# Rebuilding the prologue of a fused adaLN block: another order of the V pass, a cheaper modulation sum, and the first projections moved into it

### What does this kernel compute?

```python
mod = (silu(c) @ w_mod).reshape(1, 6, 1, -1)          # c: 1x512, w_mod: 512x3072
sa, ca, ga, sb, cb, gb = [mod[:, i] for i in range(6)]
ga, gb = sign(ga) * max(abs(ga), 0.25), sign(gb) * max(abs(gb), 0.25)
h = layernorm(x) * (1 + ca) + sa
k, q, v = W_K h, W_Q h, W_V h                          # per head, 512 -> 128
attn = softmax(causal(k q^T) / sqrt(128))              # then attn v, then W_O
x = x + ga * attention
h = layernorm(x) * (1 + cb) + sb
y = W_down(silu(gate) * up)                            # gate, up, down: FP4 weights, 512 -> 1408 -> 512
x = x + gb * (y / rms(y))
```

### What was edited?

`prologue` is rebuilt, and the head of `attention` is adapted.

- The x block is loaded ahead of the modulation weights, and 24 matmuls of 128x128 on constants stand ahead of TensorE's first section.
- Sections 0 and 1 stay four float32 matmuls of 512 columns each. For sections 2 to 5 VectorE sums the four weight chunks, each scaled by its column of silu(c) (`add_chunk`, K), and TensorE makes one matmul with ones.
- The V pass walks two head groups per block of 512 tokens in the first 32 units, and one group after another in the last 32. V0 and V1 are interleaved chunk by chunk. Three PSUM banks hold units, not two; the third is `ps_p`, which now lives through both blocks. Four store slots are used, not two; the lo slots lie over the first x block.
- GpSimd no longer makes hT_lo or the hi part of V's weights; ScalarE (H) and VectorE (L, B) do. GpSimd keeps nearly all lo parts of the weights.
- Q0, K0 and K1 of the first head are projected at the end of the prologue in three banks, and evicted there except the lo part of K1. `kq`, the tile for K and Q, lies over x blocks 1 to 3.

```diff
+    V_BANKS, V_SLOTS = 3, 4
+    x_first = sb("p_x", [P, TPB, D], F32)
+    xt = [x_first] + [start.x_rest[:, n, :].rearrange("p (t d) -> p t d", t=TPB) for n in range(NB - 1)]
...
-    vo = [sb(f"p_vo_{n}", [P, 2, HG, DH], F32R) for n in ("hi", "lo")]
-    ps_mod = ph.enter_context(nc.psum_tensor("p_psmod", [P, 2, D], F32))
+    vo = [sb("p_vo_hi", [P, V_SLOTS, HG * DH], F32R), x_first[:, :, :].bitcast(F32R)]
+    ps_mod = ph.enter_context(nc.psum_tensor("p_psmod", [P, D], F32))
     ps_t = ph.enter_context(nc.psum_tensor("p_pst", [P, DC, BT], F32))
-    ps_v = ph.enter_context(nc.psum_tensor("p_psv", [P, 2, BT], F32))
+    ps_v = ph.enter_context(nc.psum_tensor("p_psv", [P, V_BANKS - 1, BT], F32))
...
-    PE_FIRST = """M0 M1 T0.0 T0.1 T0.2 T0.3 V0 V1 T1.0 T1.1 T1.2 T1.3 V2 V3 M2 V4 V5 T2.0 T2.1 T2.2 T2.3 V6 V7 M3 V8 V9
-        T3.0 T3.1 T3.2 T3.3 V10 V11 M4 V12 V13 M5 V14 V15"""
-    ACT_FIRST = """D0 H0 H1 H2 H3 A0.0 A0.1 A0.2 D1 A0.3 Y0 Y1 A1.0 A1.1 A1.2 D2 A1.3 Y2 Y3 Y4 D3 Y5 A2.0 A2.1 A2.2 A2.3
-        Y6 Y7 Y8 Y9 A3.0 A3.1 A3.2 A3.3 Y10 Y11 Y12 Y13 Y14 Y15"""
-    DVE_FIRST = """S0 G0 N0 G1 S1 L0.0 L0.1 L0.2 L0.3 N1 X0 X1 S2 L1.0 L1.1 X2 N2 X3 G2 S3 X4 X5 L2.0 L2.1 N3 X6 X7 G3 X8
-        X9 L3.0 L3.1 X10 X11 G4 X12 X13 G5 X14 X15"""
-    POOL_FIRST = """I0 I1 I2 I3 L1.2 L1.3 J1.0 J1.1 J1.2 J1.3 L2.2 L2.3 L3.2 L3.3 WK WQ"""
-    SP_FIRST = """Rc Rm0 Rx0 Rm1 Rv0 Rx1 Rx2 Rx3 Rm2 Rm3 Rv1 O0 O1 O2 O3 Rm4 O4 O5 Rv2 Rw O6 O7 Rm5 O8 O9 O10 O11 O12 O13
-        O14 O15"""
-    V_FIRST = NT
+    PE_FIRST = """M0 M1 T0.0 T0.1 T0.2 T0.3 F V2 V3 T1.0 T1.1 T1.2 T1.3 V4 V5 V6 V7 V8 V9 V10 V11 T2.0 T2.1 T2.2 T2.3
+        V12 V13 V14 V15 V16 V17 V18 V19 T3.0 T3.1 T3.2 T3.3 V20 V21 V22 V23 V24 V25 V26 V27 V28 V29 V30 V31 M2 V32 V33
+        V34 V35 V36 V37 V38 M3 V39 V40 V41 V42 V43 V44 V45 M4 V46 V47 V48 V49 V50 V51 V52 M5 V53 V54 V55 V56 V57 V58
+        V59 V60 V61 V62 V63 UQ0 UK0 UK1"""
+    ACT_FIRST = """D0 H0.0 H0.1 H0.2 H0.3 A0.0 A0.1 A0.2 A0.3 D1 Y0 H1.0 H1.1 Y1 H1.2 H1.3 Y2 Y3 A1.0 Y4 A1.1 Y5 A1.2
+        Y6 A1.3 Y7 Y8 D2 Y9 Y10 Y11 A2.0 Y12 A2.1 Y13 A2.2 Y14 A2.3 Y15 Y16 D3 Y17 Y18 Y19 A3.0 Y20 A3.1 Y21 A3.2 Y22
+        A3.3 Y23 Y24 Y25 Y26 Y27 H2.0 H2.1 Y28 H2.2 H2.3 Y29 Y30 Y31 Y32 Y33 Y34 Y35 Y36 Y37 Y38 Y39 H3.0 H3.1 Y40
+        H3.2 H3.3 Y41 Y42 Y43 Y44 Y45 Y46 Y47 Y48 Y49 Y50 Y51 Y52 Y53 Y54 Y55 Y56 Y57 Y58 Y59 Y60 Y61 Y62 Y63 UQ0 UK0
+        UK1"""
+    DVE_FIRST = """P0.0 P0.1 P0.2 P0.3 S0 N0 G0 B0.0 G1 L0.0 P1.0 L0.1 P1.1 L0.2 P1.2 L0.3 P1.3 S1 X0 N1 X1 X2 X3 L1.0
+        X4 L1.1 X5 L1.2 X6 L1.3 X7 P2.0 P2.1 P2.2 P2.3 S2 X8 N2 X9 X10 X11 L2.0 X12 L2.1 X13 L2.2 X14 L2.3 X15 P3.0
+        P3.1 P3.2 P3.3 S3 X16 N3 X17 X18 X19 L3.0 X20 L3.1 X21 L3.2 X22 L3.3 X23 X24 X25 X26 K2.0 X27 K2.1 X28 K2.2
+        X29 K2.3 X30 X31 X32 G2 X33 K3.0 X34 K3.1 X35 K3.2 X36 K3.3 X37 X38 X39 G3 X40 K4.0 X41 K4.1 X42 K4.2 X43 K4.3
+        X44 X45 X46 G4 X47 K5.0 X48 K5.1 X49 K5.2 X50 K5.3 X51 X52 X53 G5 X54 X55 X56 X57 X58 X59 X60 X61 X62 X63 UQ0
+        UK0"""
+    POOL_FIRST = """I0.1 I0.2 I0.3 I1.0 I1.1 I1.2 I1.3 I2.0 I2.1 I2.2 I2.3 WK WQ I3.0 I3.1 I3.2 I3.3"""
+    SP_FIRST = """Rc Rx0 Rm0 Rm1 Rv0 Rx1 Rv1 Rx2 Rx3 O0 O1 O2 O3 O4 O5 Rv2 O6 O7 O8 O9 Rm2 O10 O11 O12 O13 Rw O14 O15
+        O16 O17 O18 O19 Rm3 O20 O21 O22 O23 O24 O25 O26 O27 O28 O29 O30 Rm4 O31 O32 O33 Rv3 O34 O35 O36 O37 Rm5 O38
+        O39 O40 O41 O42 O43 O44 O45 O46 O47 O48 O49 O50 O51 O52 O53 O54 O55 O56 O57 O58 O59 O60 O61 O62 O63"""
+
+    def unit_of(n):
+
+        if n < 2 * NT:
+            b, r = divmod(n, 2 * TPB)
+            return r // TPB, b * TPB + r % TPB
+        return n // NT, n % NT
+
...
+    def mod_bank(s):
+        return start.ps_p[:, :] if s == 1 else ps_mod[:, :]
+
+    def v_bank(n):
+        return start.ps_p[:, :] if n % V_BANKS == V_BANKS - 1 else ps_v[:, n % V_BANKS, :]
+
+    def first_unit(kind):
+
+        bank = {"Q0": ps_t[:, 0, :], "K0": ps_t[:, 1, :], "K1": start.ps_p[:, :]}[kind]
+        b = int(kind[1])
+        return bank, [part[:, b, :] for part in qT] if kind[0] == "Q" else [part[:, b * BT:(b + 1) * BT] for part in kT]
 
...
-                if s >= 2:
+                if 2 <= s < 4:
                     sp.wait_ge(mod_ready, s - 1)
+                elif s >= 4:
+                    sp.wait_ge(part_step, DC * (s - 3))
                 sp.dma_start(wm[:, s % 2, :, :], w_mod[:, s * D:(s + 1) * D].rearrange("(c p) d -> p c d", p=P)) \
...
+                act.wait_ge(wv_loaded, 16 * (g + 1))
+                if g >= 2:
+                    act.wait_ge(v_ready, LAST_UNIT[g - 2] + 1)
...
+            if n >= V_SLOTS:
+                act.wait_ge(v_saved[n % V_SLOTS], 2 * 16 * (n // V_SLOTS))
+            nc.scalar.activation(vo[0][:, n % V_SLOTS, :], v_bank(n), ACT.Copy).then_inc(v_hi, 1)
+
+        def project_hi(kind):
+            bank, parts = first_unit(kind)
+            act.wait_ge(start.proj_ready, UNIT_AT[kind[0], int(kind[1])] + 1)
+            if kind[0] == "Q":
+                ins = nc.scalar.activation(parts[0], bank, ACT.Copy, scale=-SOFT)
+            else:
+                ins = nc.scalar.activation(parts[0], bank, ACT.Copy)
+            ins.then_inc(start.proj_hi, 1)
...
+        def add_chunk(s, c):
+
+            chunk, scale = wm[:, s % 2, c, :], c_silu[:, c:c + 1]
+            if c == 0:
+                dve.wait_ge(wm_loaded[s], 16)
+                dve.wait_ge(mod_used, s)
+                ins = nc.vector.tensor_scalar(summed, chunk, scale, None, ALU.mult)
+            else:
+                dve.wait_ge(part_step, DC * (s - 2) + c)
+                ins = nc.vector.scalar_tensor_tensor(out=summed, in0=chunk, scalar=scale, in1=summed,
+                                                     op0=ALU.mult, op1=ALU.add)
+            ins.then_inc(part_step, 1)
+
...
         pe.wait_ge(const_ready, 3)
+        for _ in range(24):
+            nc.tensor.matmul(ps_t[:, 0, 0:P], ident[:, :], ones[:, :], start=True, stop=True)
         pe.wait_ge(wide_ready, DC)
 
         def mod_section(s):
 
-            if s >= 2:
-                pe.wait_ge(mod_used, s - 1)
-            pe.wait_ge(wm_loaded[s], 16)
-            for c in range(DC):
-                last = nc.tensor.matmul(ps_mod[:, s % 2, :], c_wide[:, c, :], wm[:, s % 2, c, :],
-                                        start=(c == 0), stop=(c == DC - 1))
+            if s < 2:
+                pe.wait_ge(wm_loaded[s], 16)
+                for c in range(DC):
+                    last = nc.tensor.matmul(mod_bank(s), c_wide[:, c, :], wm[:, s % 2, c, :],
+                                            start=(c == 0), stop=(c == DC - 1))
+            else:
+                pe.wait_ge(mod_used, s)
+                pe.wait_ge(part_step, DC * (s - 1))
+                last = nc.tensor.matmul(mod_bank(s), ones[:, :], summed, start=True, stop=True)
...
+        def value_chunk(n, c):
+
+            g, t = unit_of(n)
+            if c == 0 and n in FIRST_UNIT.values():
+                pe.wait_ge(wv_lo, HG * (g + 1))
+            if c == 0 and n >= V_BANKS:
+                pe.wait_ge(v_lo, n - V_BANKS + 1)
+            if g == 0 and t % TPB == 0:
+                wait_lo(pe, t // TPB, c)
+            dst = v_bank(n).rearrange("p (h n) -> p h n", h=HG)
+            ht = [part[:, c, t * P:(t + 1) * P] for part in (hT_hi, hT_lo)]
+            w = [part[:, g % 2, :, c * DH:(c + 1) * DH] for part in wv]
+            last = split_matmul(nc, dst, ht, w, c == 0, c == DC - 1)
+            if c == DC - 1:
+                last.then_inc(v_ready, 1)
+
         def values(n):
-
-            g, t = divmod(n, NT)
-            if t == 0:
-                pe.wait_ge(wv_lo, HG * (g + 1))
-            if n >= 2:
-                pe.wait_ge(v_lo, n - 1)
-            dst = ps_v[:, n % 2, :].rearrange("p (h n) -> p h n", h=HG)
             for c in range(DC):
-                if g == 0 and t % TPB == 0:
-                    wait_lo(pe, t // TPB, c)
-                ht = [part[:, c, t * P:(t + 1) * P] for part in (hT_hi, hT_lo)]
-                w = [part[:, g % 2, :, c * DH:(c + 1) * DH] for part in wv]
-                last = split_matmul(nc, dst, ht, w, c == 0, c == DC - 1)
-            last.then_inc(v_ready, 1)
+                value_chunk(n, c)
+
+        def first_values():
+
+            for c in range(DC):
+                for n in range(2):
+                    value_chunk(n, c)
+
+        def project(kind):
+
+            bank, _ = first_unit(kind)
+            m, b = MATS.index(kind[0]), int(kind[1])
+            if kind == "Q0":
+                pe.wait_ge(start.w_split, SPLITS)
+            if kind == "K1":
+                pe.wait_ge(v_lo, NV - 1)
+            for c in range(DC):
+                w = [part[:, m, c * DH:(c + 1) * DH] for part in (start.w_hi, start.w_lo)]
+                ht = [part[:, c, b * BT:(b + 1) * BT] for part in (hT_hi, hT_lo)]
+                last = split_matmul(nc, bank, w, ht, c == 0, c == DC - 1)
+            last.then_inc(start.proj_ready, 1)
```

(131 more changed lines are left out.)

12 lines of the change are left out of this document (3 added, 9 removed).

### What does the profiler show before the change?

The page is one execution under the profiler, slowest core; times in us unless marked ns, Lnnn a source line. Parts: engine busy times, 40 slices in busy tenths (PEclk is TensorE's granted clock), DMA queues, the critical chain, the costliest instruction groups (busy, mean ns, idle before and its releaser), DMA issues. The chain is left out here.

```text
span 2121.9 us, 36789 instructions
## 1 busy us (share of the span) xinstructions
PE 2073.7 (98%) x12049; PEld 1812.7 (85%) x12049; DVE 1357.0 (64%) x3065; ACT 1029.4 (49%) x1947; POOL 711.2 (34%) x539
## 2 busy tenths in 40 slices
PE   7999899999999999999999999999998999999898
PEld 5778699999999999999999999999997888788687
DVE  7422376675766756656667565565664778799865
ACT  3322255555555545555555555555554333788511
POOL 3310143361442624525336000000026544488300
PEclk9999999999999999999999999999999999999999
DMA  7666312212122121221212201201034776101121
GB/s 262 203 202 194 116 58 63 63 56 82 44 74 69 57 62 42 77 67 57 62 58 61 68 23 52 62 22 52 25 111 157 228 227 210 60 31 40 55 69 60
DMA packets 171419, 189.99 MB, mean 90 GB/s; under 512 B 13395, under 2 KB 119123, under 8 KB 171219
## 3 DMA queue, kind: packets, MB, share of 16 engines
q1 hardware_dynamic: 169043, 184.89, 28.2%
q10 hardware_dynamic: 2304, 4.20, 0.5%
HBM read 121.53 MB, written 67.50 MB: 89 GB/s over the span
## 5 line engine op out<-in xcount | busy, mean ns | idle before, releaser
L1065 ACT ACTIVATE pT_hi<-ps_t 128x512 fp32r<-128x512 f32 (+3 forms) x640 | 304.2, 535 | 245.3 <-PE ps_t L1003 243.2
L1146 DVE TENSOR_TENSOR pT_lo<-ps_t,pT_hi 128x512 fp32r<-128x512 f32 (+3 forms) x640 | 356.0, 603 | 58.0 <-ACT pT_hi L1065 56.6
L1073 ACT ACTIVATE probs<-probs,rmin 128x128 f32<-128x128 f32 (+15 forms) x256 | 309.3, 1210 | 162.8 <-DVE rmin L1137 162.4
L202 PE MATMUL ps_z<-pT_lo,v_hi 128*128 128x256 f32 (+1 forms) x1152 | 325.3, 282 | 0.0
L203 PE MATMUL ps_z<-pT_hi,v_lo 128*128 128x256 f32 (+1 forms) x1152 | 325.0, 282 | 0.0
L201 PE MATMUL ps_z<-pT_hi,v_hi 128*128 128x256 f32 (+1 forms) x1152 | 318.2, 276 | 0.3 <-DVE pT_lo L1146 0.3
L1003 PE MATMUL ps_t<-ident,probs 128*128 128x128 f32 x2176 | 284.4, 274 | 2.8 <-ACT probs L1073 2.8
L1003 PEld LDWEIGHTS ps_t<-ident,probs 128*128 128x128 f32 x2176 | 246.3, 141 | 11.7 <-ACT probs L1073 3.1
L201 PE MATMUL ps_s<-kT_hi,qT_hi 128*128 128x512 f32 (+3 forms) x640 | 247.0, 386 | 1.3 <-DVE qT_lo L1113 1.1
L203 PE MATMUL ps_s<-kT_hi,qT_lo 128*128 128x512 f32 (+3 forms) x640 | 231.2, 361 | 0.0
L202 PE MATMUL ps_s<-kT_lo,qT_hi 128*128 128x512 f32 (+3 forms) x640 | 230.5, 360 | 0.0
(11 more groups left out here) (148 smaller groups left out, 4126.5 us busy)
## 6 DMA issues: line engine op xcount, KB each, us to landing
scratch_v<-p_vo_hi SPq DMA_DIRECT2D x64, 256.0 KB, 2.6
scratch_v<-p_vo_lo SPq DMA_DIRECT2D x64, 256.0 KB, 3.3
v_hi<-scratch_v SPq DMA_DIRECT2D x64, 256.0 KB, 3.3
v_lo<-scratch_v SPq DMA_DIRECT2D x64, 256.0 KB, 3.8
scratch_zT<-z SPq DMA_DIRECT2D x256, 64.0 KB, 1.7
w_raw<-in_w_qkv SPq DMA_DIRECT2D x16, 512.0 KB, 3.8
o_z<-scratch_zT SPq DMA_DIRECT2D x16, 512.0 KB, 6.2
o_scales<-scratch_recips SPq DMA_DIRECT2D x16, 512.0 KB, 8.1
```

What stands on the lines that cost most here:

```text
L202: nc.tensor.matmul(dst, stat[0], mov[1], start=False, stop=False)
L1065: nc.scalar.activation(pT[0][:, slot, i % 2, 0:w], ps_t[:, (chunks_before(i) + u) % T_BANKS, 0:w], ACT.Copy).then_inc(t_hi, 1)
L1073: nc.scalar.activation(probs[:, i % 2, 0:w], probs[:, i % 2, 0:w], ACT.Exp, bias=rmin[:, i % 2:i % 2 + 1], scale=-1.0, accum_out=sums[:, i ...
L1146: nc.vector.tensor_tensor(pT[1][:, slot, i % 2, 0:w], ps_t[:, (chunks_before(i) + u) % T_BANKS, 0:w], pT[0][:, slot, i % 2, 0:w].bitcast(F ...
```

### How long did it take before?

| what | value |
|---|---|
| time, median of 3 runs (lowest to highest) | 2123.68 us (2123.6 to 2124.1) |
| profiled execution: time, span | 2123.64 us, 2121.9 us |
| granted TensorE clock over the span | 0.992 of full |
| TensorE busy over the span | 2073.7 us, 98% |
| VectorE, ScalarE, GpSimd busy | 64%, 49%, 34% |
| TensorE busy in 60 to 220 us | 158.91 of 160 us |
| VectorE busy in 60 to 220 us | 44.35 of 160 us |
| granted clock in 20 to 30 us, in 230 to 240 us | 0.73, 0.66 |

### What happened to the run time?

The edit saved 1.0% of the run time.

The changed kernel takes 2101.16 us in the median (2098.65 to 2101.61, four runs), against 2123.64 us for the kernel before in the same job: a ratio of 0.9895, 95% interval 0.9878 to 0.9912. The profiled execution has a span of 2099.5 us, 22.4 us shorter than the 2121.9 us before.

The account below looks back on a forecast made before the run. TensorE was taken to bound the kernel; 4 (start) + 10 (modulation) + 1.5 (bank and store slots) + 10 (seam) - 2.5 (coming back) = 23 us saved, which gives 2101 us, range 2095 to 2109.

Parts of the forecast that it names:

- what came back: Attention's first head: VectorE stalls about 5 us for FP4 words landing late, and TensorE about 2.5 us, taken off the saving.
- the seam: From the last V matmul to the first score pass: 20.0 us falls to 10, so 10 us saved.
- the modulation: Prologue sections: each falls from 3.59 us to about 0.9 with one matmul for four; four sections save about 10 us.
- the start: Prologue up to the end of V0 and V1: V0 at about 22 us, pair ending near 28, 4 us saved.
- work is free on VectorE: First V unit to last: work moved to VectorE costs nothing, as VectorE is busy about a quarter of that stretch.
- The strongest way to the other side: VectorE's in-order list: 16 chunk additions each cost TensorE 2 us, 32 us, ending at 2133 us; slower by over 0.2%: 0.03.
- TensorE's share: Attention's first head: TensorE loses about 2.5 us of VectorE's stall of about 5 us.
- the extra bank and store slots: V pass: they remove the few short waits on evictions, about 1.5 us saved.

### Why was the prediction right?

**Main cause.** The kernel went from 2123.64 to 2101.16 us because TensorE, which bounds it, has 12.9 us less in the V pass and 10.7 us less between the last V matmul and the first score, and starts V 3.55 us earlier; 4.63 us of that came back in attention's first head. Less what came back, the seam is worth 6.1 us, so the largest piece is the modulation, 10.3 us: summing a section's four chunks on VectorE leaves TensorE 0.86 us of its 3.43. With these four sections back on TensorE, and all else as changed, the kernel took 2112.38 us.

That the sum came within 0.5 us (23 forecast, 22.5 measured) is in part luck: the V pass and the seam gave 2.1 us more than was forecast, and the start and the first head 2.6 us less.

**That TensorE bounds the V pass, and work is free on VectorE.** Right. VectorE's busy time within the V pass rose from 75.5 to 92.0 us, and TensorE was idle there for 0.99 us in all (before 2.73). The forecast of 10 us for the sections met 10.3 by the rows. By the Trainium skill, "FP8 and Floating Point Precision" (TensorE Precision Notes), a true FP32 product takes four passes through the array. The trace comes near this: one float32 matmul of 512 columns cost 0.86 us, 3.7 times the 0.23 of a pass of a split product.

**The strongest way to the other side** was that VectorE's in-order list would hold evictions up behind the 16 chunk sums, at 2133 us. It did not happen: TensorE waits for no eviction and for no sum in the V pass. By the kernel's waits three banks give an eviction the time of two units, two banks that of one; no run took the third bank away to show that this is the reason. With two store slots, and all else as changed, one section did wait 2.1 us for its sum.

**The seam.** 10 us were forecast and 10.72 came: Q0, K0 and K1 run through in three banks while the last stores land, and 1.09 us are left of the idle 5.83, 1.48 and 1.41. About 2.5 us of the gain are the clock, which the forecast did not name: behind the 5.83 us of idle Q0's projection took 5.46 us before (granted clock 0.50 in 231 to 236.5 us) and takes 2.93 now. With the projections put back into attention these waits came back (5.46, 1.49 and 1.41 us).

**What came back.** The mechanism was named ahead: the first packed FP4 words are issued behind V and the next weights, and VectorE now meets them before they land. VectorE's stall was forecast at about 5 us and was 4.27; the forecast's own terms, 7 + 5 - 7.7, give 4.3. The mis-sized term is TensorE's share: 2.5 us forecast, 4.63 measured. TensorE idled 2.65 us, near the forecast, and what the sum left out is the low clock after that idle, granted 0.83 in 230 to 240 us. With the words loaded ahead of V the kernel took 2096.46 us, and the stall, the idle and the low clock were all gone.

**The start.** 4 us forecast, 3.55 measured. In the forecast V begins at about 22 us and the interleaved pair, paced by the chain of evictions, ends near 28. It ended at 28.34, but that pace was wrong: the pair's matmuls follow each other without a wait. It took 7.18 us because part of it ran at 1.2 GHz after 2.62 us of idle (granted clock 0.86 in 20 to 32 us); in executions without that, it took 5.59. And the forecast did not name the 24 matmuls on constants, to which about 2.5 of the 3.55 us belong: without them V began at 23.65 us, not 21.16, and the kernel took 2103.56.

**Where the reason was wrong though the sum held.** The prediction put "the extra bank and store slots" down as an extra worth 1.5 us. The V pass beyond its sections did get 2.6 us shorter (12.88 - 10.3), but the slots are no extra: with two slots and all else as changed the kernel took 2110.66 us, 9.5 more, while the kernel before with four took 2120.01 beside 2121.67. The step that failed is the reading of slots from the waits before the change. There ScalarE waited 20 times for a store, 55.5 us in all, and 17 of these waits came after 100 us, when its last step for h was done (by 74 us): nothing but evictions stood behind them. In the new lists the h of the next block and the weight splits stand between the evictions, and on VectorE the chunk sums; with two slots TensorE waited 3.8 us for h, 3.2 for evictions and 2.1 for a sum. With four slots ScalarE waits for no store.

Of the 2.6 us, 1.7 are idle time of TensorE that is gone (2.73 us before, 0.99 now). How much of it belongs to the third bank, to the two-group order or to the slots was not separated.

### What carries over to other kernels?

When a change moves a stage's work ahead of a block boundary, list what the next block loads in its first microseconds and in which order they are met: the work that moved was also the cover for those loads, and here putting two loads ahead of nine others was worth 4.7 us. The worth of a buffer is a property of the order it stands in, and is read from what stands behind the wait in the same engine's list and in the lists that follow it, not from the wait's size in another order. On a TensorE-bound stretch, a sum of scaled chunks in float32 ahead of one matmul is cheaper for TensorE than accumulating the chunks in the array (0.86 against 3.43 us a section here), if a quieter engine can hold it.

### What did the runs show of the hardware that was not expected?

**The clock dip at V's start comes and goes.** After the same idle time, 2.6 us, ahead of V0, the granted clock in 20 to 32 us was 0.86 in the profiled executions of the changed kernel, of the one with the first projections back in attention and of the one with the first FP4 words loaded ahead of V. It was 1.00 in those with sections 2 to 5 back on TensorE and with two store slots. With the dip the pair V0 and V1 takes 7.18 us, without it 5.59: 1.6 us of scatter between executions. That is about half of the 2.96 us by which the changed kernel's timed runs spread; that it is the cause of that spread is not shown. The page "TensorE: Matmul & The Clock Gate" of the Trainium skill (Part 1, What's actually happening) calls the warm-up at a kernel's start "run-variable". The dip here comes behind idle time within the kernel, and it varies too.

**Normalising four tiles took 1.92 us or 5.64 us.** It took 1.92 us in the first block of tokens, 5.64 in the second and 1.92 again in the third and fourth. VectorE's timeline of the changed kernel for the second and third:

```profile
29.29 5.64 DVE L648 TENSOR_SCALAR tile_z<-p_xrest,p_mv,p_rstd 128x512 f32<-128x512 f32 x4
...
53.02 1.92 DVE L648 TENSOR_SCALAR tile_z<-p_xrest,p_mv,p_rstd 128x512 f32<-128x512 f32 x4
```

GpSimd's timeline of the same kernel beside the second block:

```profile
29.04 5.60 POOL L548 TENSOR_TENSOR p_wv_lo<-p_wvraw,p_wv_hi 128x512 fp32r<-128x512 f32 x4 [9.10 <-ACT p_wv_hi L586]
```
The slow four ran beside GpSimd's weight splits; beside the same four in the third and fourth blocks GpSimd ran nothing. TensorE's one wait inside the V pass (0.99 us, for the transposes' input) comes behind the slow four, and there is none in the later blocks. The page "SBUF — State Buffer" of the Trainium skill (SBUF: two separate sides) says that VectorE and GpSimd share a port pair as an exclusive lock, held for a whole instruction; VectorE takes it in a 2-port mode or with two SBUF inputs. The trace agrees so far, as VectorE's four were slow only beside GpSimd and ended within 0.3 us of GpSimd's four (34.93 and 34.64 us). Whether these four run in such a mode no run here shows, and none took GpSimd's work away.
